# A new prologue, 15 squarings, and the experts' weights rotated in the last attention step

**Trace summary.** How to read it: one execution, slowest core, us unless ns; L and a number is a source line. 1 busy time by engine, 2 the same in 40 slices (tenths; PEclk the granted TensorE clock), 3 DMA queues, 4 the chain that set the end, 5 groups by cost and what they waited for, 6 DMA issues and landing times.

```text
span 528.8 us, 13981 instructions
## 1 busy us (share of the span) xinstructions
PE 506.4 (96%) x4375; PEld 403.2 (76%) x4375; DVE 432.5 (82%) x1205; ACT 313.9 (59%) x647; POOL 213.4 (40%) x333
## 2 busy tenths in 40 slices
PE   8779999999999999999999989999999999999994
PEld 7667766766766767766656688999999999999993
DVE  7758788888888888888897269898989898989745
ACT  1223577777787777777885545555555555555441
POOL 7752553334434443334244033434343434434220
PEclk9989999999999999999998999999999999999998
DMA  7732033332223333332202000020102010101000
GB/s 223 255 106 75 19 94 92 89 90 79 67 65 79 91 92 92 84 88 73 63 15 62 1 1 1 1 51 2 51 0 50 0 50 0 50 0 30 1 22 20
DMA packets 33655, 30.67 MB, mean 58 GB/s; under 512 B 3223, under 2 KB 32452, under 8 KB 33492
## 3 DMA queue, kind: packets, MB, share of 16 engines
q1 hardware_dynamic: 33620, 30.23, 20.6%
HBM read 10.78 MB, written 2.14 MB: 24 GB/s over the span
## 4 chain that ended last, share of the span: by engine, by line
PE 88%; DVE 7%; issue 1%; DMA 1%; POOL 1%; ACT 0%; SPq 0%; DVEq 0%; POOLq 0%; ACTq 0%
PE smax L1076 17%; PE st L1050 16%; PE smax L879 16%; PE pv L789 11%; PE pv L1050 5%; PE mx L932 3%; PE pv L828 3%; PE pv L839 2%; PE st L885 2%; PE my L940 2%; DVE row_max L1310 2%; PE mx L811 1%; PE pv L822 1%; DMA w_attn<-in_w_attn 1%; PE my L797 1%
## 5 line engine op out<-in xcount | busy, mean ns | idle before, releaser
L1310 DVE TENSOR_REDUCE row_max<-smax 128x2 f32<-128x512 f32 x256 | 165.1, 684 | 30.7 <-PE smax L879 30.0
L652 ACT ACTIVATE prob<-st 128x512 f32<-128x512 f32 x256 | 140.2, 589 | 53.8 <-PE st L885 53.2
L723 ACT ACTIVATE prob<-smax,vec_cols 128x512 f32<-128x512 f32 x128 | 87.7, 685 | 93.2 <-PE smax L1076 92.0
L1076 PE MATMUL smax<-stacks 128*128 128x512 f32 x384 | 119.7, 420 | 0.0
L1050 PEld LDWEIGHTS st<-ew_rot,prob 128*128 128x128 f32 x768 | 100.0, 191 | 9.2 <-ACT prob L723 0.8
L879 PE MATMUL smax<-stacks 60*128 60x256 f32 x512 | 102.6, 311 | 4.4 <-DVE row_max L1310 2.1
L879 PEld LDWEIGHTS smax<-stacks 60*128 60x128 f32 x512 | 71.2, 185 | 44.2 <-DVE row_max L1310 21.5
L885 PE MATMUL st<-stacks 62*128 62x256 f32 x512 | 103.1, 315 | 0.8 <-ACT prob L652 0.8
L1050 PE MATMUL st<-ew_rot,prob 128*128 128x128 f32 x768 | 101.2, 275 | 0.0
L885 PEld LDWEIGHTS st<-stacks 62*128 62x128 f32 x512 | 71.6, 186 | 3.0 <-issue 1.3
L789 PE MATMUL pv<-prob,v_blocks 128*32 128x256 f32 x1024 | 70.2, 393 | 0.0
(11 more groups left out here) (219 smaller groups left out, 800.5 us busy)
## 6 DMA issues: line engine op xcount, KB each, us to landing
stacks<-qk_parts SPq DMA_DIRECT2D x128, 128.0 KB, 2.4
w_ffn<-in_w_ffn SPq DMA_DIRECT2D x1, 2051.0 KB, 16.6
gate_b<-mod_dram SPq DMA_DIRECT2D x16, 128.0 KB, 2.9
mod_b<-mod_dram SPq DMA_DIRECT2D x16, 128.0 KB, 2.9
out<-prob SPq DMA_DIRECT2D x8, 256.0 KB, 2.3
stacks<-max_rows SPq DMA_DIRECT2D x64, 8.0 KB
mod_b<-mod_dram SPq DMA_DIRECT2D x16, 64.0 KB, 3.1
w_attn<-in_w_attn SPq DMA_DIRECT2D x1, 768.0 KB, 6.1
```

The source lines that it names most:

```text
L652: act.activation(prob[:, n % 8, :], st_bank[n % 2][:], ACT.Exp, scale=SCALE).then_inc(exp_done, 1)
L723: act.activation(hid[:, c % 4, :], smax_bank[c % 2][:], ACT.Gelu, bias=b1c[:, c:c + 1]).then_inc(gelu_ok, 1)
L1076: last = pe.matmul(smax_bank[c % 2][:], w1_parts[:, wi, P * c:P * (c + 1)], xn_parts[:, p, xi, :], start=i == 0, stop=i == 2)
L1310: dve.tensor_reduce(row_max[:, (u + 1) % 2, place(n, u + 1)[2], :], smax_bank[n % 2][:].rearrange("p (t k) -> p t k", t=TPB), AX_X, ALU.ma ...
```

**Starting point.**

- median of three runs: 532.11 us (528.0 to 533.5)
- profiled execution, its own time: 530.51 us
- its span: 528.8 us
- TensorE matmul busy: 506.4 us, 96%
- VectorE busy: 432.5 us, 82%
- ScalarE busy: 313.9 us, 59%
- GpSimd busy: 213.4 us, 40%
- mean granted TensorE clock: 0.987

**Reference program.**

```python
mod = (silu(c) @ wmod).reshape(16, 6, 1, 128)
sa, ca, ga, sb, cb, gb = (mod[:, i] for i in range(6))
ga, gb = (sign(g) * maximum(abs(g), 0.25) for g in (ga, gb))
h = layernorm(x) * (1 + ca) + sa
x = x + ga * attention(h)          # 16 heads of 8, softmax over 256 keys
h = layernorm(x) * (1 + cb) + sb
x = x + gb * ffn(h)

def ffn(x):
    xn = layernorm(x) * ln_g + ln_b
    abel = gelu(xn @ aw1 + ab1) @ aw2 + ab2
    w = softmax of the two largest of xn @ gate_w + gate_b, 0 for the rest
    moe = sum over e of w[e] * (gelu(xn @ ew1[e] + eb1[e]) @ ew2[e] + eb2[e])
    nonabel = moe @ expm(gens[0]) @ expm(gens[1]) @ expm(gens[2]) @ expm(gens[3])
    gate = sigmoid([abel, nonabel] @ gc_w + gc_b)
    return x + abel * (1 - gate) + nonabel * gate
```

**Modification.** The weights for attention come in two loads, with the columns needed first in front. Batch 0 is normalised by VectorE, and batches 0 and 1 are projected in straight code ahead of step -1; steps -4 to -2 are gone, and batches 2 and 3 are projected in steps -1 and 0. ScalarE fills most of the buffers that GpSimd filled. The series of ten steps becomes a chain of four steps on terms grouped by three, made from the generators' second and third powers: two steps ahead of step -1, and two in it. The scaling starts a factor of two higher, and there are 15 squarings. Step -1 also gets matmuls on the half of the array that the scores leave free. The rows of the modulation are made at the end of step -1, the FFN's first weights are loaded in step 0, and the rotations are multiplied and the experts' weights rotated within the last attention step.

```diff
-SQUARINGS = 16
-TAYLOR = 10
+SQUARINGS = 15
+CHAIN = 4
...
 def iterations(eng, step):
-    step(-4, -4, 0)
-    step(-3, -3, 1)
-    step(-2, -2, 2)
-    between()
     step(-1, -1, 3)
     step(0, 0, 0)
...
 # SyncE
-sp.dma_start(w_attn[:].rearrange("p j e -> p (j e)"), a["w_attn"]).then_inc(w_attn_in, 16)
+sp.dma_start(w_attn[:, 0:5]..., a["w_attn"][:, 0:5 * EMB]).then_inc(w_attn_in, 16)
+sp.dma_start(w_attn[:, 5:12]..., a["w_attn"][:, 5 * EMB:12 * EMB]).then_inc(w_attn_rest_in, 16)
+sp.dma_start(x_keep[:, 2:8, :], ...)
+sp.wait_ge(split_ok, 1)
+sp.wait_ge(stack_init[0], 2)
+stack_rows(sp, 0, STACK_ROWS[0:2])
+sp.dma_start(w_ffn[:, CHUNKS * P:], ...).then_inc(w_ffn_in, 16)
...
 # GpSimd
+root_of(0)
+pool.wait_ge(gen_steps, 8)
+unit(0, 1)
+normalise_x(1)
+unit(1, 0)
+normalise_x(2)
+split_stack(1, 1)
...
 # ScalarE
+clear_v(0)
+modulate(0)
+fill_stack(k_stack, 1, 0, 1.0)
+bias_qk(0, 0)
+act.activation(gen_t[:], pv_bank[1]..., ACT.Identity).then_inc(gen_t_ok, 1)
+place_v(0, 0)
+stack_rows(act, 0, STACK_ROWS[2:4])
+act.activation(gen3_t, pv_bank[1]..., ACT.Identity).then_inc(gen3_ok, 1)
...
+modulate(1)
+clear_v(1)
+bias_qk(1, 1)
...
 # TensorE, ahead of step -1
+x_turn(0)
+project_qk(0, w_qk[0])
+for g in range(NG):
+    last = pe.transpose(pv_bank[1][:, P * g:P * (g + 1)], gen[:, g, :], ident[:])
+project_v()
+powers(pv_bank[0], gen_t[:], gen[:])
+powers(pv_bank[1], gen2, gen_t[:])
+chain(0)
+x_turn(1)
+project_qk(1, w_qk[1])
+chain(1)
+project_v()
+keep_busy(4)
...
 # TensorE, in the steps
+if f == -1 and n < 13:
+    beside(n, t)
-if (f, n) in SERIES_AT:
-    horner(SERIES_AT.index((f, n)))
+if n in (0, 2):                       # f == -1
+    chain(2 + n // 2)
+if n == 13:                           # f == -1
+    modulation_rows()
 # TensorE, last attention step
-square_turn(SQUARINGS, smax_bank[1])  # n == 1
-square(SQUARINGS, smax_bank[1])       # n == 5
-if n == 9:
+if n == 2:
     pe.wait_ge(rot_ok, SQUARINGS)
     ...
-if n in (11, 13, 15):
-    rotate_product((n - 11) // 2)
+if n in (4, 6, 8):
+    rotate_product((n - 4) // 2)
+if n in (10, 11, 13, 14):
+    rotate_weights((10, 11, 13, 14).index(n))
 # TensorE, first FFN block
-rotate_weights(0)                     # c == 0
-rotate_weights(1)
-pe.wait_ge(ew2_rot_ok, 2)             # c == 1
-rotate_weights(2)
-rotate_weights(3)
 # VectorE
+for t in range(TPB):
+    last = dve.tensor_scalar(xhat[:, t, :], tile(t), mv[:, t, 0:1], rstd[:, t:t + 1], ALU.subtract, ALU.mult)
+last.then_inc(xhat_ok, 1)
+norms()
+modulation_cols()
+scale_generators()
+add_first(4)
+add_first(3)
+split_qk(dve, 0)
+row_stats(1)
...
+take_chain(0)
+add_second(1)
+take_chain(1)
```

More of the change, by code:

```diff
@@ L120, in build @@
         w_attn = sb("w_attn", [P, 12, EMB])
-        w_qk = [[w_attn[:, 2 * s + i, :] for i in range(2)] for s in range(2)]
-        wv, wo = (w_attn[:, i, :] for i in (4, 5))
-        wmod = w_attn[:, 6:12, :].rearrange("p j e -> p (j e)")
+        w_shift = [w_attn[:, i, :] for i in range(2)]
+        w_qk = [[w_attn[:, i, :] for i in pair] for pair in ((2, 3), (5, 6))]
+        wv, wo = (w_attn[:, i, :] for i in (4, 7))
+        w_gate_msa = w_attn[:, 8, :]
+        w_rows = w_attn[:, 9:12, :].rearrange("p j e -> p (j e)")
         w_ffn = sb("w_ffn", [P, 2 * CHUNKS * P + EXPERTS])
@@ L163, in build @@
         v_blocks = sb("v_blocks", [P, BUFS, TPB, HEADS, VW])
+        terms = [prob[:, i, :].rearrange("p (g j) -> p g j", g=NG) for i in range(CHAIN + 1)]
+        gen2, gen3_t = (prob[:, CHAIN + 1 + i, :].rearrange("p (g j) -> p g j", g=NG) for i in range(2))
         stats = sb("stats", [P, TPB, 6])
@@ L259, in build @@
             sem(n) for n in ("gen_abs_ok", "gen_sums_done", "gen_steps", "gen_turned", "gen_t_ok", "series_done"))
+        unit_steps, unit_ok, term_steps, gen2_ok, gen3_ok = (
+            sem(n) for n in ("unit_steps", "unit_ok", "term_steps", "gen2_ok", "gen3_ok"))
         series_ok, rot_turned_sq, rot_t_sq_ok, square_done, square_steps, rot_ok = (
@@ L298, in build @@
             sem(n) for n in ("diff_ok", "base1", "base2", "base_ok", "y_fin"))
-        x_in = [sem(f"x_in{i}") for i in range(3)]
+        x_in = [sem(f"x_in{i}") for i in range(4)]
         tiles_clear = sem("tiles_clear")
@@ L321, in blocks, with iterations @@
             step(BLOCKS, BLOCKS, 0)
-        def iterations(eng, step, between):
-            step(-4, -4, 0)
-            step(-3, -3, 1)
-            step(-2, -2, 2)
-            between()
+        def iterations(eng, step):
             step(-1, -1, 3)
@@ L350, in split_qk, with chunk_ratio, stack_rows @@
             eng.tensor_tensor(low, qk[:], high.bitcast(F32), ALU.subtract).then_inc(split_ok, 1)
-        SERIES_AT = [(-1, n) for n in (4, 7, 10, 13)] + [(0, n) for n in (0, 2, 4, 6, 8, 10)]
+        def chunk_ratio(i):
+            return 1.0 / ((3 * i + 1) * (3 * i + 2) * (3 * i + 3))
+        STACK_ROWS = ((0, 0, 0), (1, 1, 1), (2, 1, 0), (3, 0, 1))
+        def stack_rows(eng, u, rows):
+            for row, q_part, k_part in rows:
+                for stack, part in ((k_stack, 2 + k_part), (q_stack, q_part)):
+                    eng.dma_start(stack[row:P:8, u].bitcast(F32), qk_parts[:, part, :].bitcast(F32)).then_inc(stack_in[u], 16)
         @block.sync
@@ L411, in load_size @@
                 load_modulation(q1, r, slice(2, 3), size_in)
-            iterations(sp, step, lambda: None)
+            iterations(sp, step)
             for i in range(2):
@@ L480, in front, with root_of, normalise_x @@
                 pool.tensor_tensor(h4, h4, over(r, 0), ALU.add).then_inc(h2_ok, 1)
+            def root_of(bb):
+                pool.wait_ge(stat_ok, bb + 1)
+                need(pool, x_turned, bb)
+                settle(pool, p_settled)
+                pool.tensor_scalar(var_eps[:], mv[:, :, 1], EPS, None, ALU.add).then_inc(var_ok, 1)
+                pool.wait_ge(var_ok, bb + 1)
+                pool.tensor_tensor(rstd[:], var_eps[:], neg_half[:], ALU.pow).then_inc(rstd_ok, 1)
+            def normalise_x(bb):
+                root_of(bb)
+                pool.wait_ge(rstd_ok, bb + 1)
+                pool.tensor_tensor(xhat[:], x_keep[:, bass.ds(TPB * bb, TPB), :], mv[:, :, 0:1].to_broadcast([P, TPB, EMB]), ALU.subtract).then_inc(xsub_ok, 1)
+                pool.wait_ge(xsub_ok, bb)
+                pool.tensor_tensor(xhat[:], xhat[:], rstd[:].rearrange("p (t o) -> p t o", o=1).to_broadcast([P, TPB, EMB]), ALU.mult).then_inc(xhat_ok, 1)
@@ new lines, in split_stack, with init_stack, select_diag @@
+            def split_stack(bb, v):
+                pool.wait_ge(stack_in[(v - 1) % BUFS], stacked(bb - 1, (v - 1) % BUFS))
+                need(pool, qk_ok, bb + 1)
+                settle(pool, p_settled)
+                split_qk(pool, bb)
+            def init_stack(v):
+                pool.memset(k_stack[:, v].bitcast(F32), 1.0).then_inc(stack_init[v], 1)
+                pool.memset(q_stack[:, v].bitcast(F32), 0.0).then_inc(stack_init[v], 1)
+            def select_diag(bound, sign, done):
+                for i in range(4):
+                    rows = diag[32 * i:32 * (i + 1)]
+                    pool.affine_select(out=rows, in_=rows, compare_op=ALU.is_ge, fill=0.0, base=bound,
+                                       pattern=[[-sign * EXPERTS, BT], [0, EMB]], channel_multiplier=sign).then_inc(diag_steps, 1)
+                pool.wait_ge(diag_steps, done + 4)
@@ L502, in step @@
[L502 to L520, removed]
+                if f == BATCH - 3:
+                    pool.wait_ge(ffn_const, 5)
+                    pool.wait_ge(max_split, 2 * b + 2)
+                    select_diag(0, 1, 0)
@@ L522, in step @@
+                if 0 <= f and 0 <= f + 4 < BATCH + (f == 1):
+                    normalise_x(b + 4)
+                if f == 0:
+                    init_stack(3)
                 if 0 <= f + 1 < BATCH:
                     split_max(b + 1, (u + 1) % BUFS, 0)
+                if f == -1:
+                    init_stack(2)
+                    normalise_x(3)
                 if 0 <= f + 3 < BATCH:
[L525 to L531, removed]
+                    split_stack(b + 3, (u + 3) % BUFS)
@@ L549, in step @@
                     pool.tensor_tensor(xs, xs, gate_b[:, p, 1:2, :].to_broadcast([P, TPB, EMB]), ALU.add).then_inc(gated_ok, 1)
[L550 to L561, removed]
+            iterations(pool, step)
             def ffn(q, f, p):
@@ L599, in _, with fill @@
             act.wait_ge(c_turned, 1)
-            act.activation(vec_cols[:], mx[:, 32:32 + NVEC], ACT.Identity)
-            act.activation(c_t[:], mx[:, 0:BATCH], ACT.Identity).then_inc(c_t_ok, 1)
+            act.activation(vec_cols[:], st_bank[1][:, 32:32 + NVEC], ACT.Identity)
+            act.activation(c_t[:], st_bank[1][:, 0:BATCH], ACT.Identity).then_inc(c_t_ok, 1)
+            def fill(dst, value):
+                n = 1
+                for size in dst.shape[1:]:
+                    n = n * size
```

(210 more changed lines are left out.)

230 lines of the change are left out of this document (114 added, 116 removed).

**Forecast.** It took the kernel as bound by TensorE for most of its span, behind a serial prologue, and summed 532.1 - 15 - 5 - 4 = 508 us, 8 times in 10 between 499 and 517.

**Effect.** Run time went up by 1.2%.

The changed kernel takes 536.88 us (median of four runs, 534.20 to 538.85) against 530.09 us for the kernel before in the same series. The ratio is 1.0117, with a 95% interval from 1.0066 to 1.0167. A few executions end in a slower state, and ratios use the fast runs alone, so that they need not equal the quotients of the medians. The profiled execution took 537.03 us, its span is 535.2 us.

What follows compares the result with a forecast made beforehand.

Steps and rivals of the forecast that it cites:

- They move into the last attention step, which also loses a squaring: 4 us net: Start of the FFN: rotated weights (1.98 us TensorE, over 2 us VectorE) leave the chain for the last attention step; 4 us gained.
- The first scores at about 20 us: 15 us earlier: Prologue: smaller first load, fills on ScalarE, batch 0 normalised on VectorE, two batches before scores; from 34.87 to about 20 us.
- 5 us net: First scores to step 1's projection: ten series steps go (10.9 us); chain steps 2.2, added matmuls 3, modulation rows 1 come in.
- The strongest way to the other side: Prologue's serial VectorE and GpSimd order and large loads hold back the first full step, stall the next: 535 us; slower 0.03.

**Why the prediction was wrong.**

It forecast 508 us, from a gain of 15 us at the first scores, 5 us in the two steps behind them and 4 us at the end. Measured were 536.88 us, against 530.09 before, a ratio of 1.0117 (1.0066 to 1.0167). By the two profiles the end is 12.20 us worse than forecast, the two steps 11.33 us and the first scores 5.91 us; the steps between lost 1.03 us, for which there was no term.

**The main cause of the slowdown** is the last attention step, which went from 21.41 to 31.31 us; the +9.90 us exceed the loss of the whole kernel. The moved product of the rotations makes TensorE wait there for a copy that ScalarE makes only behind five other operations. Behind this 2.28 us of idle time TensorE's granted clock is at 0.50 (1.2 of 2.4 GHz) for 20.24 us, against 6.40 us in the kernel before. With ten matmuls put into the gap, and nothing else changed, the clock stayed at 1.00, the step took 22.26 us and the kernel 528.82 us (ratio 0.9951, 0.9908 to 0.9995). With the rotations back at their old places the step took 16.47 us and the kernel 525.0 us (ratio 0.9853, 0.9732 to 0.9974). So of the 14.84 us between the step as changed and the step with the rotations back, 9.05 us are the low clock, and 5.79 us are what the moved work and its wait take at full clock; each step is read from one execution, and the medians of the kernels with the gap open and filled with ten matmuls differ by 8.06 us. With the gap kept and only the weights' rotation put back, the clock still fell, for 19 us, and the kernel took 534.91 us. Nor is it an accident of the profiled executions: the mean granted clock of a whole run is 0.953 to 0.972 in the 24 runs of the three kernels with the gap, and 0.970 to 0.988 in the 20 runs with ten or twenty matmuls in it.

**"They move into the last attention step, which also loses a squaring: 4 us net"** is the step that failed: instead of 4 us gained, the end lost 8.20 us (9.90 less 1.70). It took work off the chain at the start of the FFN and let the last attention step carry it for nothing, with no wait and at full clock.
- In the last step the chain was already TensorE's. At full clock the weights alone take 3.49 us there (1.09, 0.89, 1.09 and 0.42 with ten matmuls in the gap). With the rotations at their old places the step was 4.94 us shorter than in the kernel before. The worth of the missing squaring was not tried by itself: in the kernel before, 6.40 us of the step ran at 0.50, which is about 3.2 us more than at 1.00, and the squaring and its turn took 1.14 and 0.60 us; by these rows most of the 4.94 us would be the clock (an estimate).
- At the start of the FFN the change gave back 1.70 us and not 4. The 1.98 us of TensorE and the VectorE operations did leave the chain, but the last of the moved work came late. VectorE makes the rotated biases (L1446) behind three other operations of its list, out of the buffer that the FFN's first matmuls write, so TensorE waits 1.70 us for it, and then 0.22 us for the first Gelu:

```profile
307.58 0.68 DVE L1446 TENSOR_TENSOR gen_abs<-smax,diag 128x512 f32<-128x512 f32 x1
308.41 0.94 PE L1197 MATMUL smax<-stacks 128*128 128x512 f32 x3 [1.70 <-DVE gen_abs L1446]
309.42 1.28 ACT L804 ACT_TABLE_LOAD   x1 [2.90 <-PE smax L1197]
311.46 1.16 PE L1171 MATMUL pv<-w_ffn,prob 128*128 128x128 f32 x8 [0.22 <-ACT prob L804]
```

  In the kernel before TensorE was busy without a break from 298.09 to 304.00 us; it rotated weights from 300.46 to 302.44 us, while ScalarE loaded its table and applied the first Gelu:

```profile
299.54 1.28 ACT L723 ACT_TABLE_LOAD   x1 [0.93 <-PE smax L1076]
300.83 0.69 ACT L723 ACTIVATE prob<-smax,vec_cols 128x512 f32<-128x512 f32 x1
```

  The Trainium skill, "ScalarE: Activation LUTs", section "What ACT_TABLE_LOAD costs", gives about 1283 ns for the load itself; the trace agrees, with 1.28 us.

**"The first scores at about 20 us: 15 us earlier"** was right in its direction and too large: they came at 25.78 us, 9.09 us earlier, and in three of the five other profiled executions with this prologue at about 23.4 us. The projection of the second batch stands in TensorE's list behind the first step of the new chain, and that waits for the generators' powers on VectorE and ScalarE (1.95 and 0.24 us of idle time). The turn of that batch started at 21.48 us, later than the sum had the scores themselves.

**"5 us net" in steps -1 and 0** went the other way: the stretch from the first scores to the projection in step 1 took 54.68 us against 48.35, +6.33. The sum counted TensorE's work, and of that it was near. What was not in it are waits, and the clock behind them. The stretch before, the stretch after, and in the changed kernel two waits with what follows each:

```profile
34.87:83.22 48.35, 47.84 (x421) 34.48 (x421) 39.25 (x74) 27.21 (x62) 20.25 (x38) 1.00 0.25 69
25.78:80.46 54.68, 45.28 (x394) 30.25 (x395) 42.03 (x78) 29.95 (x69) 26.81 (x43) 0.91 0.46 113
...
41.00:43.40 2.40, 0.56 (x3) 0.35 (x4) 2.14 (x5) 0.44 (x4) 2.24 (x4) 1.00 0.65 154
44.90:48.10 3.20, 3.20 (x13) 2.07 (x13) 2.29 (x7) 1.94 (x5) 0.00 (x0) 0.50 1.08 256
51.70:56.30 4.60, 0.00 (x1) 0.00 (x1) 4.41 (x7) 0.00 (x0) 2.54 (x2) 0.86 0.11 19
55.00:61.40 6.40, 5.10 (x36) 3.28 (x37) 4.12 (x8) 2.63 (x6) 3.03 (x6) 0.50 0.17 27
```

TensorE's idle time rose from 0.51 to 9.40 us. It stands still for 1.84 and 4.60 us while VectorE first copies out and then finishes the modulation rows, between maxima of the scores, in its own list; the kernel before made these rows in its prologue. Each time the clock is at 0.50 behind it. TensorE's busy time fell by 2.56 us although 8.30 us of it (3.20 and 5.10) ran at 0.50; at 1.00 these would have been about 4.15 us less, and the work about 6.7 us less than before, where the sum had 5 (an estimate). That GpSimd's fills stretch two of VectorE's operations there was shown by moving the fills (2.43 and 1.85 us became 0.28 each; TensorE's longest wait there was 2.02 us, against 2.94 to 4.81 us in five profiled executions with the fills in place); the kernel then took 533.97 us, a ratio of 1.0062 (1.0016 to 1.0109), which the interval of the changed kernel overlaps. What the kernel would gain without all these waits was not tried, and the stretch varies: it took 52.33 to 55.82 us in the profiled executions of four other kernels that leave the prologue and these steps as they are here.

**The strongest way to the other side** named the first full step held back by serial work and large loads, and the step after it stalled, at 535 us. The time came out near it by chance. The first full step did lose time to serial work on VectorE, and in the step after it TensorE waited 1.33 us for a transfer of maxima, issued right behind a load of FFN weights (whether that load delayed it was not tried). But these stages took back only 6.33 of the 9.09 us, the projection in step 1 still came 2.76 us earlier than before, and the loss came from the end, which the prediction had as a gain.

**What to carry to other kernels.**

Work moved to another stage has to be read against the engine that is the chain where it lands, and against the wait that its last piece makes where the next stage begins: here 1.98 us of TensorE's work left the start of the FFN, and 1.70 us of waiting for VectorE's end of it came in. Where TensorE's list waits on a copy that a busy engine makes late in its own list, look at the granted clock behind the gap as well as at the gap; here 2.28 us of waiting cost 9.05 us more in the step behind it, and ten matmuls that nothing reads gave them back. With the rotations back at their old places TensorE waited 0.57 us for the same copy and its clock did not fall in that step; that kernel's ratio, 0.9853, was the lowest, but its interval overlaps that of the kernel with the ten matmuls.

**What the runs showed of the hardware.**

The low clock outlasted its cause. Behind an idle time of 2.28 us TensorE was at half clock for 20.24 us although its record shows matmuls without a break; with ten matmuls in the idle time and the same list behind it, it stayed at full clock. In the two other profiled kernels that kept this gap (2.29 us in each) the clock fell too. What kept it down for so long is not shown; the rotation of the weights is not needed for it, as without it the clock was at 0.50 for 19 us. The Trainium skill, "TensorE: Matmul & The Clock Gate", section "What's actually happening", has the clock gated to half when the engine is idle and released when it is busy; the two levels agree with the traces, but here the release took 20 us of gap-free record, and the measurement decides.

Idle time alone does not tell whether it falls. At the start of the FFN TensorE stood idle for 1.7 us in the kernels with ten and with twenty matmuls put into the gap of the last step; with ten the clock stayed at 1.00, with twenty it was 0.64 on average over the 4 us behind it.

Two fills by GpSimd (1.80 and 1.94 us) stretched two of VectorE's 16 x 256 operations from 0.28 to 2.43 and 1.85 us. The Trainium skill, "SBUF — State Buffer", section "Who interferes with whom", says that `copy`, `cast` and `tensor_scalar` operations of VectorE can enter modes that take a pair of ports shared with GpSimd, and that whichever engine issues first blocks the other for its whole instruction. That moving the fills restored 0.28 us agrees with such blocking; which engine issued first, the rows do not show.
